# Unread products behind arrivals, two weight splits moved, and normed rows written in halves, in a four-layer cross-attention kernel

## Chip, cores and metric

The program runs on the 8 cores of one Trainium2 chip. Each core takes one batch element; nothing passes between them. The time of a run is that of the slowest core, in device microseconds. Engines are called PE (TensorE, matmul), DVE (VectorE), ACT (ScalarE), POOL (GpSimd) and SP (SyncE, which here only issues DMAs).

## What is computed

Per batch element, `x` (112 x 512) passes through four cross-attention layers whose context (375 x 512) stays the same:

```python
# L0, L3 (latent): keys and values from concat(ctx, x); 16 heads of 32
q = x @ q_w + q_b;  kv = concat(ctx, x) @ kv_w + kv_b
attn = softmax(where(mask, q @ k / 32, -inf)) @ v
y = rmsnorm(attn @ out_w + out_b + x) ;  x = gelu(y @ w1 + b1) @ w2 + b2 + x
# L1: twice layernorm + attention with 16 heads of 128 and one bias key/value, then an MLP
# L2: layernorm + attention (16 heads of 32), then layernorm + MLP
x = x + attention(layernorm(x), ctx) ;  x = x + gelu(layernorm(x) @ w1 + b1) @ w2 + b2
```

All weights are float32. Products whose precision matters are made from three: each operand is split into a rounded high part (fp32r) and the remainder, and hi*hi + hi*lo + lo*hi are added in the bank.

## The kernel before

**Units of weights.** All weights are cut into units of 128 x 2048 (1 MB), named by use and group: `("k", g)`, `("v", g)`, `("q", g)`, `("o", g)` for the attention groups g = 0 (L0), 1 to 8 (L1's two attentions), 9 (L2) and 10 (L3), and `("w1", m, u)`, `("w2", m, u)` for MLP m. SP brings each in two halves of 512 KB (the first keys in four quarters) into one of 12 slots of SBUF, in the order of first use. `place_units` gives each unit its slot ahead of time; SP waits until the slot's last owner has been read. A unit that is split also takes a second slot for its high part ("HIGH").

**Splits.** A split of a piece is ACT's copy of it to the high slot (L749) and DVE's subtraction in place (L889), 128 x 1024 each. `k`, `v`, `o` and `w2` units are split; `q` and `w1` units are used as they are, in full fp32.

**One list sets the order.** `make_plan` writes out a list of items; every engine walks through the same list and issues its own part of each item, so an item's place sets its place on all engines' queues. `split` has a part on ACT and one on DVE. `boundary(i, between, behind)` is the passage between stages: `add` (DVE adds the product to the residual), `layernorm` (DVE statistics, POOL's power of -1/2 at L541, DVE's normed row `z`, L1015 or L1017), then `between`, unread products (`warm`, L562, the identity times itself), `turn_h` (PE transposes the row at L672 into four chunks; ACT writes chunks 0 and 1 of `hT`, DVE 2 and 3), again unread products, then `behind`. The query and the first MLP layer read the chunks in the order 0, 2, 1, 3 and wait for each half of their weights (`query`, L602).

**Softmax stretches.** `wide_attention(g, fillers)` treats groups 0, 9 and 10: eight pairs of heads n, each with `turn` (PE transposes the probabilities of two heads, L630; ACT copies them to `turned`), `norm` of pair n+1 (DVE, L970, L974), `scores` of n+3 (PE L618; DVE masks and takes the extreme, L962) and `exps` of n+2 (ACT L808), then `fillers[n]`, and after each second pair `out` (PE, three products) and `pv` (PE L651) with ACT's and DVE's copies into `O`. The splits of `v(10)` are fillers 0 and 2 of group 9's stretch, those of `o(10)` are fillers 0 and 2 of group 10's.

**The start.** PE multiplies the identity 34 times into bank `T_B` as soon as POOL has made it, then waits for the splits of the context and the first keys. Keys are made in 12 products per chunk of 128 columns (four chunks of k, three products each); two chunks stand ahead of the first query, 24 products.

Of the kernel before, what the change touches and what calls it, by code (L numbers as in the profile page):

```python
# [23 lines left out]
ALU = mybir.AluOpType  # L24
# [3 lines left out]
B, LQ, LC, D = 8, 112, 375, 512  # L28
# [52 lines left out]
for _n, _k in VECTORS:  # L81
# [3 lines left out]

WARM = {("start", 0): 34, ("norm", 7): 12, **{("norm", i): 4 for i in (0, 1, 2, 3, 4)}, **{("h", i): 3 for i in range(8)},
        ("turn", 9, 0): 2, ("turn", 9, 1): 2, ("turn", 9, 2): 1, ("turn", 10, 0): 1, ("turn", 10, 1): 1, ("scores", 9): 3}
# [7 lines left out]
def make_plan():  # L95
# [13 lines left out]
    def put(*items):  # L109
        plan.extend(items)  # L110
# [4 lines left out]
    def split(unit, pieces=(0, 1)):  # L115
        put(*[("split", unit, i) for i in pieces])

    def pair(kind, g, n):
# [72 lines left out]

    put(("warm", "start", 0))

# [24 lines left out]
    mlp(1, [("o", 9)])  # L218
    boundary(4, [("values", 9, 1)], [("query", 9)])
    v_10, o_10 = both(("v", 10)), both(("o", 10))  # L220
    put(*pair("scores", 9, 0), *pair("exps", 9, 0), ("other queries", 9), ("values", 9, 2), *pair("norm", 9, 0))
    put(*pair("scores", 9, 1), *pair("exps", 9, 1), ("warm", "scores", 9), *pair("scores", 9, 2))
    wide_attention(9, [[v_10[0]], [], [v_10[1]], [], [], [("values", 10, 0)], [], []], [("values", 10, 1)])
    boundary(5, [("values", 10, 2)])
    mlp(2, [("k", 10)])

    boundary(6, [], [("x_split", 1), ("query", 10), ("keys", 10, 0), ("keys", 10, 1)])
    put(*pair("scores", 10, 0), *pair("exps", 10, 0), ("other queries", 10), ("keys", 10, 2), *pair("norm", 10, 0))
    put(*pair("scores", 10, 1), *pair("exps", 10, 1), ("values", 10, 3), *pair("scores", 10, 2))
    wide_attention(10, [[o_10[0]], [("keys", 10, 3)], [o_10[1]], [], [], [], [], []])  # L230
    boundary(7)
# [20 lines left out]

READS = ("keys", "values", "query", "out", "fc1", "fc2")

UNITS, SPLITS, SPLIT_AT, LAST_READ = [], [], {}, {}
for _item in PLAN:
    _u = _item[1] if _item[0] in ("split", "load") else unit_of(_item) if _item[0] in READS else None
    if _u is not None and _u not in UNITS:
        UNITS.append(_u)
    if _item[0] == "split" and _u not in SPLITS:  # L260
        SPLIT_AT[_u] = sum(pieces_of(u) for u in SPLITS)
        SPLITS.append(_u)
    if _item[0] in READS:
        LAST_READ[_u] = _item
# [4 lines left out]
for _i, _item in enumerate(PLAN):  # L269
    _u = _item[1] if _item[0] in ("split", "load") else unit_of(_item) if _item[0] in READS else None  # L270
    if _u is not None:
        FIRST.setdefault(_u, _i)
DONE = {_u: PLAN.index(LAST_READ[_u]) if LAST_READ[_u] else PLAN.index(("split", _u, 1)) for _u in UNITS}
AHEAD = 6


def place_units():
# [4 lines left out]
    idle, taken, owner, nth = list(range(SLOTS)), {}, [None] * SLOTS, 0  # L282
    splits = {PLAN.index(("split", u, 0)): u for u in SPLITS if u[0] != "ctx"}

# [78 lines left out]
def program(nc, ctx_d, xt_d, x_d, w_d, vec_d, rows_d, value_rows_d, mask_int_d, mask_bool_d, out_d):  # L363
    with ExitStack() as st:
# [187 lines left out]
        def _(pe):  # L552
# [111 lines left out]
            def turn_h(item, i):  # L664

                src = x if NORMS[i][0] == "turn" else z
                if NORMS[i][0] == "turn":
                    pe.wait_ge(added, i + 1)
                else:
                    pe.wait_ge(normed, POWERED.index(i) + 1)  # L670
                for k in range(KC):
                    last = pe.transpose(half_bank((PV_B, O_B), k), src[0:LQ, k * P:(k + 1) * P], ident[0:LQ, 0:LQ])  # L672
                    if k % 2 == 1:
                        last.then_inc(h_mm, 1)
# [22 lines left out]
            def warm(item, where, *which):  # L697

                count = WARM.get((where, *which), 0)
                if where in ("turn", "scores"):  # L700
                    users = [u for u in KV_USERS if PLAN.index(u) < PLAN.index(item)]
                    pe.wait_ge(*kv_free(users[-2]))
                    warm_up(KV_B[len(users) % 2], count)
                    return
                if where != "start":
                    old = [u for u in T_USERS if PLAN.index(u) < PLAN.index(item)][-1]
                    pe.wait_ge(*tq_free(old, 0))
                warm_up(T_B, count)
# [33 lines left out]
        def _(act):  # L742
# [113 lines left out]
            for item in PLAN:  # L856
                if item[0] == "split":
                    split(item, *item[1:])
# [27 lines left out]
        def _(dve):  # L886
# [112 lines left out]
            def layernorm(item, i):  # L999
# [13 lines left out]
                dve.wait_ge(powered, POWERED.index(i) + 1)  # L1013
                if kind == "rms":
                    dve.tensor_scalar(z[0:LQ, :], src[0:LQ, :], rstd[0:LQ, 0:1], None, ALU.mult).then_inc(normed, 1)  # L1015
                else:
                    dve.tensor_scalar(z[0:LQ, :], src[0:LQ, :], mean, rstd[0:LQ, 0:1], ALU.subtract, ALU.mult).then_inc(normed, 1)  # L1017

# [35 lines left out]
            for item in PLAN:  # L1054
                if item[0] == "split":
                    split(item, *item[1:])
# [109 lines left out]
```

## Time and profile before

| | |
|---|---|
| median of 3 runs | 523.1 us (522.83 to 523.39) |
| the profiled execution's own time | 523.27 us |
| its span on the slowest core (core 2) | 521.3 us |
| spans of the other cores | 517.4 to 521.1 us |
| PE / weight loads / DVE / ACT / POOL busy, core 2 | 96 / 83 / 59 / 56 / 3% |
| mean DMA rate | 162 GB/s |

The span runs from the first to the last instruction of a core; 2.0 us of the execution's time lie around it. Busy PE time counts overlapping matmuls whose ends are modelled, so 96% does not say that PE works at its peak. Times in the rows below count from the start of the core's span. A wait in square brackets is the idle time of the engine ahead of the row and what ended it. PE's unread and full-fp32 products show two records each.

### The profile page before, as it was taken

To read this page: it belongs to the slowest core of one execution; us is meant where nothing else is said; L and a number is where in the kernel's file an instruction comes from. 1 tells how busy PE (TensorE), PEld (TensorE's weight loads), DVE (VectorE), ACT (ScalarE), POOL (GpSimd) and SP (SyncE) were. 2 spreads that over 40 slices of the span, in tenths; PEclk is the share of its full clock that TensorE was granted. 3 is DMA by queue.
4 is the path that set the end of the run, shared out by engine and by line. 5 is a ranking of instruction groups with operands and counts; after the bars stand their busy time and mean duration, and the time that the engine had idled before them with its cause. 6 is when DMAs were issued, how large, how long until landed. Compare 5 with 4: busy or idle time off the path is not lost.

```text
span 521.3 us, 9212 instructions; the slowest of 8 cores (517.4 to 521.3 us)
## 1 busy us (share of the span) xinstructions
PE 500.8 (96%) x3424; PEld 433.7 (83%) x3424; DVE 310.1 (59%) x684; ACT 294.0 (56%) x640; POOL 17.2 (3%) x38
## 2 busy tenths in 40 slices
PE   7899999999989999999999999999999999999897
PEld 7767789888969999988989989898876697876785
DVE  2486834766575656755564656637668365388372
ACT  2358745564465646745565655646458465279371
POOL 2000000010000000010000000000000000000000
PEclk9899999999999999999999999999999999999999
DMA  7998247991420725473080734768990069920000
GB/s 183 280 257 321 88 152 202 294 291 68 153 90 1 234 90 176 150 213 128 1 288 35 220 105 157 248 180 248 332 311 16 9 186 302 334 94 2 2 1 18
DMA packets 24394, 84.21 MB, mean 162 GB/s; under 512 B 3040, under 2 KB 3824, under 8 KB 24352
## 3 DMA queue, kind: packets, MB, share of 16 engines
q1 hardware_dynamic: 22848, 80.70, 49.6%
q0 software_dynamic: 1216, 2.55, 2.0%
q8 instruction: 29, 0.48, 0.4%
q10 hardware_dynamic: 288, 0.37, 0.3%
q14 instruction: 13, 0.11, 0.1%
HBM read 83.37 MB, written 0.23 MB: 160 GB/s over the span
## 4 chain that ended last, share of the span: by engine, by line
PE 72%; issue 15%; DVE 6%; ACT 3%; DMA 2%; POOL 1%; SPq 0%; POOLq 0%; ACTq 0%
PE bank L555 15%; PE bank L557 14%; PE bank L556 14%; PE bank L684 8%; PE bank L602 6%; PE bank L618 5%; PE bank L630 4%; DVE wsp L889 3%; PE bank L643 3%; DMA raw<-weights 2%; ACT wsp L749 2%; PE bank L562 1%; PE bank L651 1%; PE bank L672 1%; ACT prob L808 1%
## 5 line engine op out<-in xcount | busy, mean ns | idle before, releaser
L889 DVE TENSOR_TENSOR wsp<-raw,wsp 128x1024 fp32r<-128x1024 f32 (+1 forms) x100 | 118.0, 1202 | 38.1 <-ACT wsp L749 37.9
L749 ACT ACTIVATE wsp<-raw 128x1024 fp32r<-128x1024 f32 (+1 forms) x100 | 101.2, 1040 | 13.6 <-PE bank L557 12.7
L555 PE MATMUL bank<-ctx,wsp 128*128 128x376 f32 (+1 forms) x176 | 64.5, 366 | 3.7 <-DVE wsp L889 3.7
L556 PE MATMUL bank<-ctx,wsp 128*128 128x376 f32 (+1 forms) x176 | 60.9, 346 | 0.0
L557 PE MATMUL bank<-ctx,wsp 128*128 128x376 f32 (+1 forms) x176 | 60.8, 346 | 0.0
L684 PEld LDWEIGHTS bank<-hT,raw 128*128 128x128 f32 x512 | 58.7, 192 | 0.8
L684 PE MATMUL bank<-hT,raw 128*128 128x112 f32 x512 | 58.9, 275 | 0.0
L555 PE MATMUL bank<-wsp,ctx 128*128 128x512 f32 (+3 forms) x140 | 57.5, 411 | 0.8 <-DVE wsp L889 0.8
L557 PE MATMUL bank<-wsp,ctx 128*128 128x512 f32 (+3 forms) x140 | 55.2, 395 | 0.0
L556 PE MATMUL bank<-wsp,ctx 128*128 128x512 f32 (+3 forms) x140 | 55.0, 393 | 0.0
L749 ACT ACTIVATE V<-bank 128x512 f32<-128x512 f32 (+3 forms) x35 | 20.9, 597 | 47.0 <-PE bank L557 47.0
L618 PE MATMUL bank<-K,Q 32*112 32x488 f32 (+2 forms) x240 | 45.9, 374 | 1.1 <-issue 0.8
L602 PE MATMUL bank<-hT,raw 128*128 128x112 f32 x352 | 41.0, 275 | 0.0
L602 PEld LDWEIGHTS bank<-hT,raw 128*128 128x128 f32 x352 | 40.3, 192 | 0.1
L555 PEld LDWEIGHTS bank<-ctx,wsp 128*128 128x128 f32 x176 | 33.5, 190 | 7.3 <-issue 6.2
L630 PE MATMUL bank<-ident,prob 112*128 112x112 f32 (+3 forms) x272 | 36.5, 263 | 3.0 <-DVE prob L974 2.1
L630 PEld LDWEIGHTS bank<-ident,prob 112*128 112x128 f32 (+3 forms) x272 | 29.4, 142 | 9.4 <-issue 6.0
L890 DVE SCALAR_TENSOR_TENSOR K<-bank,vec,K 128x375 fp32r<-128x375 f32 (+2 forms) x44 | 27.5, 625 | 15.0 <-ACT K L750 15.0
L618 PEld LDWEIGHTS bank<-K,Q 32*112 32x112 f32 (+1 forms) x240 | 27.9, 172 | 9.9 <-issue 3.0
L808 ACT ACTIVATE prob<-prob,low 112x488 f32<-112x488 f32 (+1 forms) x48 | 31.8, 672 | 7.6 <-DVE low L962 7.6
L557 PEld LDWEIGHTS bank<-ctx,wsp 128*128 128x128 f32 x176 | 33.6, 191 | 1.2
L556 PEld LDWEIGHTS bank<-ctx,wsp 128*128 128x128 f32 x176 | 33.6, 191 | 1.0
(96 smaller groups left out, 767.5 us busy)
## 6 DMA issues: line engine op xcount, KB each, us to landing
raw<-weights SPq DMA_DIRECT2D x150, 512.0 KB, 7.9
brow<-bias_rows POOLq DMA_DIRECT2D x9, 224.0 KB, 7.0
raw<-weights SPq DMA_DIRECT2D x4, 256.0 KB, 11.7
raw<-ctx_t SPq DMA_DIRECT2D x2, 375.0 KB, 8.2
hT<-x_t ACTq DMA_DIRECT2D x1, 224.0 KB, 6.0
x<-x_rows POOLq DMA_DIRECT2D x1, 224.0 KB, 12.2
out<-x SPq DMA_DIRECT2D x1, 224.0 KB, 2.3
mask_i<-mask_int POOLq DMA_DIRECT2D x1, 164.1 KB, 10.6
```

What stands on the lines that cost most here:

```text
L555: pe.matmul(out, lhs(HI), rhs(HI), start=start, stop=False)
L556: pe.matmul(out, lhs(HI), rhs(LO), start=False, stop=False)
L557: return pe.matmul(out, lhs(LO), rhs(HI), start=False, stop=stop)
L602: last = pe.matmul(half_bank((T_B, Q_B), c), w[:, k, c * P:(c + 1) * P], hT[:, k, :], start=k == H_ORDER[0], stop=k == H_ORDER[-1])
L618: last = pe.matmul(S_B[S_USERS.index(user) % 2][0:LQ, 0:L.cols], Q[r, a, c * LQ:(c + 1) * LQ], K[r, slot, b, 0:L.cols], start=(a, b) == (H ...
L630: last = pe.transpose((T_B, Q_B)[n][0:m, t * LQ:(t + 1) * LQ], prob[0:LQ, score_row(g, SCORE[g, c] + j), t0:t0 + m], ident[0:LQ, 0:LQ])
L643: last = pe.matmul(PV_B[:, 0:LQ], V[0:m, g % 2, t, c * P:(c + 1) * P], PT[0:m, CHUNK[g, c] % 2, t * LQ:(t + 1) * LQ], start=t == 0, stop=t ...
L684: last = pe.matmul(b[:, c * LQ:(c + 1) * LQ], w[:, k, c * P:(c + 1) * P], hT[:, k, :], start=k == H_ORDER[0], stop=k == H_ORDER[-1])
L749: return act.activation(dst, src, ACT.Copy, scale=scale)
L808: act.activation(row, src, ACT.Exp, bias=low[0:LQ, n % 8:n % 8 + 1], scale=-1.0, accum_out=den[0:LQ, n % 8:n % 8 + 1]).then_inc(s_exp, 1)
L889: return dve.tensor_tensor(dst, src, hi.bitcast(F32), ALU.subtract)
L890: return dve.scalar_tensor_tensor(dst, src, bias, hi.bitcast(F32), ALU.add, ALU.subtract)
```

## The change

- `WARM`: the 34 unread products at the start become 18, and two new lots follow: 6 once the second half of the context has arrived, 5 once the first quarter of the first keys has. PE waits for the arrival ahead of each lot.
- `v(10)`: ACT's two pieces (`split hi`) now stand in boundary 4 between `layernorm` and `values(9, 1)`, DVE's two (`split lo`) behind `turn_h`, ahead of query 9. Group 9's stretch has no split left.
- `o(10)`: its two splits stand ahead of the first two keys chunks of group 10, in boundary 6. Group 10's stretch has none left.
- As a unit is ranked by its first use, v(10) is brought ahead of q(9), and `place_units` gives 13 units another slot: q(9) takes the slot behind w2(1,0), v(10) that behind w1(1,1); w2(2,2) takes q(9)'s slot; high parts move likewise (v(10)'s behind w2(1,3), o(10)'s behind q(10)).
- DVE writes the normed row in two halves of 256 columns and counts each; PE's transposes of chunks 0 and 1 wait for the first, those of 2 and 3 for the second.

```diff
-WARM = {("start", 0): 34, ("norm", 7): 12, ...
+WARM = {("start", 0): 18, ("ctx", 0): 6, ("k", 0): 5, ("norm", 7): 12, ...
...
+    def halves(kind, unit):
+
+        return [("split " + kind, unit, piece) for piece in (0, 1)]
...
-    put(("warm", "start", 0))
+    put(("warm", "start", 0), ("warm", "ctx", 0), ("warm", "k", 0))
...
-    boundary(4, [("values", 9, 1)], [("query", 9)])
-    v_10, o_10 = both(("v", 10)), both(("o", 10))
+    boundary(4, [*halves("hi", ("v", 10)), ("values", 9, 1)], [*halves("lo", ("v", 10)), ("query", 9)])
+    o_10 = both(("o", 10))
...
-    wide_attention(9, [[v_10[0]], [], [v_10[1]], [], [], [("values", 10, 0)], [], []], [("values", 10, 1)])
+    wide_attention(9, [[], [], [], [], [], [("values", 10, 0)], [], []], [("values", 10, 1)])
...
-    boundary(6, [], [("x_split", 1), ("query", 10), ("keys", 10, 0), ("keys", 10, 1)])
+    boundary(6, [], [("x_split", 1), ("query", 10), o_10[0], ("keys", 10, 0), o_10[1], ("keys", 10, 1)])
...
-    wide_attention(10, [[o_10[0]], [("keys", 10, 3)], [o_10[1]], [], [], [], [], []])
+    wide_attention(10, [[], [("keys", 10, 3)], [], [], [], [], [], []])
...
-                else:
-                    pe.wait_ge(normed, POWERED.index(i) + 1)
                 for k in range(KC):
+                    if NORMS[i][0] != "turn" and k % 2 == 0:
+                        pe.wait_ge(normed, 2 * POWERED.index(i) + k // 2 + 1)
                     last = pe.transpose(half_bank((PV_B, O_B), k), src[0:LQ, k * P:(k + 1) * P], ident[0:LQ, 0:LQ])
...
-                if where != "start":
+                if where in ("ctx", "k"):
+                    pe.wait_ge(*in_raw((where, 0), where == "ctx"))
+                elif where != "start":
...
-                if kind == "rms":
-                    dve.tensor_scalar(z[0:LQ, :], src[0:LQ, :], rstd[0:LQ, 0:1], None, ALU.mult).then_inc(normed, 1)
-                else:
-                    dve.tensor_scalar(z[0:LQ, :], src[0:LQ, :], mean, rstd[0:LQ, 0:1], ALU.subtract, ALU.mult).then_inc(normed, 1)
+                for half in (slice(0, D // 2), slice(D // 2, D)):
+                    if kind == "rms":
+                        dve.tensor_scalar(z[0:LQ, half], src[0:LQ, half], rstd[0:LQ, 0:1], None, ALU.mult).then_inc(normed, 1)
+                    else:
+                        dve.tensor_scalar(z[0:LQ, half], src[0:LQ, half], mean, rstd[0:LQ, 0:1], ALU.subtract, ALU.mult).then_inc(normed, 1)
```


What this does to the queues, at the places that matter. PE at the start, with the semaphores it waits for; before:

```order
L562 MATMUL bank<-ident 128x128 [waits masks_cleared,constants]
L562 MATMUL bank<-ident 128x128 x33
L555 MATMUL bank<-ctx,wsp 128x488 [waits weights_split,x_split]
L556 MATMUL bank<-ctx,wsp 128x488
L557 MATMUL bank<-ctx,wsp 128x488
```

and now:

```order
L572 MATMUL bank<-ident 128x128 [waits masks_cleared,constants]
L572 MATMUL bank<-ident 128x128 x17
L572 MATMUL bank<-ident 128x128 [waits unit_in0_half1]
L572 MATMUL bank<-ident 128x128 x5
L572 MATMUL bank<-ident 128x128 [waits first_keys_in0]
L572 MATMUL bank<-ident 128x128 x4
L565 MATMUL bank<-ctx,wsp 128x488 [waits weights_split,x_split]
```

Five unread products fewer in all, and 11 of those left stand behind two new waits (`unit_in0_half1` is the context's second half, `first_keys_in0` the first quarter of the keys).

ACT from boundary 4 into L2's softmax stretch (`V<-bank` is the copy of a values tile, `wsp<-raw` a split's high part); before:

```order
L745 ACT_TABLE_LOAD
L745 ACTIVATE warm<-zero 128x1
L749 ACTIVATE V<-bank 128x512
L750 ACTIVATE hT<-bank,vec 128x112 x2
L750 ACTIVATE prob<-bank,vec 128x112 x4
L808 ACTIVATE prob,den<-prob,low 112x375 x2
L749 ACTIVATE V<-bank 119x512
L808 ACTIVATE prob,den<-prob,low 112x375 x2
L749 ACTIVATE turned<-bank 128x336 x2
L808 ACTIVATE prob,den<-prob,low 112x375 x2
L749 ACTIVATE wsp<-raw 128x1024
L749 ACTIVATE turned<-bank 128x336 x2
```

and now:

```order
L757 ACT_TABLE_LOAD
L757 ACTIVATE warm<-zero 128x1
L761 ACTIVATE wsp<-raw 128x1024 x2
L761 ACTIVATE V<-bank 128x512
L762 ACTIVATE hT<-bank,vec 128x112 x2
L762 ACTIVATE prob<-bank,vec 128x112 x4
L820 ACTIVATE prob,den<-prob,low 112x375 x2
L761 ACTIVATE V<-bank 119x512
L820 ACTIVATE prob,den<-prob,low 112x375 x2
L761 ACTIVATE turned<-bank 128x336 x2
L820 ACTIVATE prob,den<-prob,low 112x375 x2
L761 ACTIVATE turned<-bank 128x336 x2
```

The split between the exponentials and the turned copies is gone (the second, further on, as well), and both pieces stand ahead of the values copy and of `hT`.

DVE at the same boundary, from the normed row to the residual; before:

```order
L1012 TENSOR_SCALAR rstd<-moments 112x1
L1017 TENSOR_SCALAR prob<-x,moments,rstd 112x512
L1037 TENSOR_SCALAR hT<-bank,vec 128x112 x2
L947 CAST Q<-prob 128x112
L889 TENSOR_TENSOR Q<-prob,Q 128x112
```

and now:

```order
L1024 TENSOR_SCALAR rstd<-moments 112x1
L1030 TENSOR_SCALAR prob<-x,moments,rstd 112x256 x2
L1050 TENSOR_SCALAR hT<-bank,vec 128x112 x2
L901 TENSOR_TENSOR wsp<-raw,wsp 128x1024 x2
L959 CAST Q<-prob 128x112
L901 TENSOR_TENSOR Q<-prob,Q 128x112
```

The row is written by two instructions, and the two subtractions stand ahead of the first query cast.

ACT from query 10 into L3's softmax stretch; before:

```order
L750 ACTIVATE prob<-bank,vec 128x112 x4
L750 ACTIVATE K<-bank,vec 128x488 x2
L808 ACTIVATE prob,den<-prob,low 112x488 x2
L750 ACTIVATE K<-bank,vec 128x488
L808 ACTIVATE prob,den<-prob,low 112x488 x2
L749 ACTIVATE V<-bank 112x512
L749 ACTIVATE turned<-bank 128x448 x2
L808 ACTIVATE prob,den<-prob,low 112x488 x2
L749 ACTIVATE wsp<-raw 128x1024
L749 ACTIVATE turned<-bank 128x448 x2
L808 ACTIVATE prob,den<-prob,low 112x488 x2
```

and now:

```order
L762 ACTIVATE prob<-bank,vec 128x112 x4
L761 ACTIVATE wsp<-raw 128x1024
L762 ACTIVATE K<-bank,vec 128x488
L761 ACTIVATE wsp<-raw 128x1024
L762 ACTIVATE K<-bank,vec 128x488
L820 ACTIVATE prob,den<-prob,low 112x488 x2
L762 ACTIVATE K<-bank,vec 128x488
L820 ACTIVATE prob,den<-prob,low 112x488 x2
L761 ACTIVATE V<-bank 112x512
L761 ACTIVATE turned<-bank 128x448 x2
L820 ACTIVATE prob,den<-prob,low 112x488 x2
```

The first piece stands between the query and the first keys copy, the second between the two keys copies.

## Rows read from the trace of the kernel before

**Rows 1.** Spans and granted clocks of the cores: core 2 and core 5.

```profile
core 2: 521.3 us, clock 0.996
...
core 5: 519.3 us, clock 0.999
```

**Rows 2.** Timeline, core 2, start. Columns: start us, us, engine, line, operation, count [idle <- releaser].

```profile
2.10 9.31 PE L562 MATMUL bank<-ident 128*128 128x128 f32 x68 [2.10 <-DVE bank L1051]
...
11.58 0.83 ACT L749 ACTIVATE ctx<-raw 128x752 fp32r<-128x752 f32 x1 [3.81 <-DMA raw<-ctx_t]
...
13.66 2.60 ACT L749 ACTIVATE wsp<-raw 128x512 fp32r<-128x512 f32 x4 [0.78 <-DMA raw<-weights]
...
15.16 0.48 PE L555 MATMUL bank<-ctx,wsp 128*128 128x488 f32 x1 [3.74 <-DVE wsp L889]
...
22.09 3.72 PE L602 MATMUL bank<-hT,raw 128*128 128x112 f32 x32
```

**Rows 3.** Windows, core 2: length, PE, PEld, DVE, ACT, POOL busy, clock, DMA share, GB/s.

```profile
15.50:18.80 3.30, 3.30 (x10) 2.69 (x9) 1.84 (x8) 0.68 (x2) 0.00 (x0) 0.50 1.02 151
```

**Rows 4.** Timeline of PE, core 5, start.

```profile
13.98 0.46 PE L555 MATMUL bank<-ctx,wsp 128*128 128x488 f32 x1 [2.05 <-DVE wsp L889]
...
19.38 0.37 PE L602 MATMUL bank<-hT,raw 128*128 128x112 f32 x2
20.01 0.36 PE L602 MATMUL bank<-hT,raw 128*128 128x112 f32 x1 [0.26 <-DMA raw<-weights]
```

**Rows 5.** Timeline of PE, core 2, L2's softmax stretch.

```profile
389.07 0.81 PE L630 MATMUL bank<-ident,prob 112*128 112x112 f32 x6
389.72 0.62 PE L562 MATMUL bank<-ident 128*128 128x128 f32 x4
...
391.42 0.79 PE L651 MATMUL bank<-turned,V 128*32 128x112 f32 x24 [0.38 <-issue]
392.57 0.81 PE L630 MATMUL bank<-ident,prob 112*128 112x112 f32 x6 [0.36 <-DVE prob L974]
...
396.45 0.48 PE L555 MATMUL bank<-wsp,O 128*112 128x512 f32 x1
...
398.05 0.81 PE L630 MATMUL bank<-ident,prob 112*128 112x112 f32 x6
...
399.96 0.81 PE L630 MATMUL bank<-ident,prob 112*128 112x112 f32 x6
```

**Rows 6.** Chain that ended last, core 2, same stretch: start us, us, what.

```profile
389.70 0.95 ACT wsp L749
...
390.67 1.22 DVE wsp L889
```

**Rows 7.** DMA issues, core 2, 7.35 to 7.6 us: KB, us to landing.

```profile
raw<-weights SPq DMA_DIRECT2D x1, 512.0 KB, 14.0
```

**Rows 8.** DMA issues, core 2: at 356.9 (v(10), first half), at 426.9 (o(10), first half).

```profile
raw<-weights SPq DMA_DIRECT2D x1, 512.0 KB, 8.3
...
raw<-weights SPq DMA_DIRECT2D x1, 512.0 KB, 6.7
```

**Rows 9.** Timeline, core 2, boundary 4 and query 9.

```profile
375.17 0.60 ACT L749 ACTIVATE V<-bank 128x512 f32<-128x512 f32 x1 [1.99 <-PE bank L557]
...
379.61 0.22 DVE L947 CAST Q<-prob 128x112 fp32r<-128x112 f32 x1 [2.15 <-ACT prob L750]
...
380.91 0.77 PE L618 MATMUL bank<-K,Q 32*112 32x376 f32 x6
```

**Rows 10.** Timeline of ACT, core 2, L3's softmax stretch.

```profile
473.44 1.05 ACT L749 ACTIVATE wsp<-raw 128x1024 fp32r<-128x1024 f32 x1
```

**Rows 11.** Groups by form of DVE, and who waited for tile rstd (us, times).

```profile
L974 DVE TENSOR_SCALAR prob<-prob,rden 112x376 f32<-112x376 f32 x32 | 13.3, 416 | 1.1
...
L1017 DVE TENSOR_SCALAR prob<-x,moments,rstd 112x512 f32<-112x512 f32 x5 | 2.7, 546 | 3.4 <-POOL rstd L541 3.4
...
  PE bank L672: 1.9, 3
```

More of the change, by code:

```diff
@@ L83 @@
     NV += _k
-WARM = {("start", 0): 34, ("norm", 7): 12, **{("norm", i): 4 for i in (0, 1, 2, 3, 4)}, **{("h", i): 3 for i in range(8)},
+WARM = {("start", 0): 18, ("ctx", 0): 6, ("k", 0): 5, ("norm", 7): 12, **{("norm", i): 4 for i in (0, 1, 2, 3, 4)}, **{("h", i): 3 for i in range(8)},
         ("turn", 9, 0): 2, ("turn", 9, 1): 2, ("turn", 9, 2): 1, ("turn", 10, 0): 1, ("turn", 10, 1): 1, ("scores", 9): 3}
@@ L253, with split_item @@
 READS = ("keys", "values", "query", "out", "fc1", "fc2")
+SPLIT = ("split", "split hi", "split lo")
+def split_item(unit, piece):
+    return ("split", unit, piece) if ("split", unit, piece) in PLAN else ("split hi", unit, piece)
 UNITS, SPLITS, SPLIT_AT, LAST_READ = [], [], {}, {}
 for _item in PLAN:
-    _u = _item[1] if _item[0] in ("split", "load") else unit_of(_item) if _item[0] in READS else None
+    _u = _item[1] if _item[0] in (*SPLIT, "load") else unit_of(_item) if _item[0] in READS else None
     if _u is not None and _u not in UNITS:
         UNITS.append(_u)
-    if _item[0] == "split" and _u not in SPLITS:
+    if _item[0] in SPLIT and _u not in SPLITS:
         SPLIT_AT[_u] = sum(pieces_of(u) for u in SPLITS)
@@ L269 @@
 for _i, _item in enumerate(PLAN):
-    _u = _item[1] if _item[0] in ("split", "load") else unit_of(_item) if _item[0] in READS else None
+    _u = _item[1] if _item[0] in (*SPLIT, "load") else unit_of(_item) if _item[0] in READS else None
     if _u is not None:
         FIRST.setdefault(_u, _i)
-DONE = {_u: PLAN.index(LAST_READ[_u]) if LAST_READ[_u] else PLAN.index(("split", _u, 1)) for _u in UNITS}
+DONE = {_u: PLAN.index(LAST_READ[_u]) if LAST_READ[_u] else PLAN.index(split_item(_u, 1)) for _u in UNITS}
 AHEAD = 6
@@ L282, in place_units @@
     idle, taken, owner, nth = list(range(SLOTS)), {}, [None] * SLOTS, 0
-    splits = {PLAN.index(("split", u, 0)): u for u in SPLITS if u[0] != "ctx"}
+    splits = {PLAN.index(split_item(u, 0)): u for u in SPLITS if u[0] != "ctx"}
     def enough(at, spare, following):
@@ L856, in _ @@
             for item in PLAN:
-                if item[0] == "split":
+                if item[0] in ("split", "split hi"):
                     split(item, *item[1:])
@@ L1054, in _ @@
             for item in PLAN:
-                if item[0] == "split":
+                if item[0] in ("split", "split lo"):
                     split(item, *item[1:])
```

## The prediction

> **What bounds the kernel now.** I read the spans and clocks of the cores first, since the metric is the slowest core. Core 2 takes 521.3 us at a mean clock of 0.996, core 5 takes 519.3 at 0.999 [rows 1]. The page shows TensorE (PE) busy for 96% of the span, so a microsecond is to be had only where PE stands still, runs at its lower clock, or is held back by short waits. I looked for all three.
>
> At the start of core 2, PE multiplies the identity, unread, from 2.10 for 9.31 us, stands idle for 3.74 us, and begins the first keys at 15.16. VectorE's (DVE's) split of the first key weights ends that wait. Their first quarter reaches ScalarE (ACT) at 13.66, the context's second half at 11.58. The query follows at 22.09 [rows 2]. Between 15.5 and 18.8 the granted clock is 0.50, which is 1.2 GHz; the idle time stands right before it [rows 3]. On core 5 the idle time is only 2.05 us. Its 24 key products take 13.98 to 19.38, 5.40 us, where core 2 takes 15.16 to 22.09, 6.93 us, for the same work [rows 2, 4]. The low clock so costs 1.5 us. Behind the query both cores need about 499 us more (521.3 - 22.09 = 499.2; 519.3 - 20.01 = 499.3), so what the start gives is kept to the end [rows 1, 2, 4].
>
> In L2's softmax stretch the starts of `turn` (six transposes) show the rhythm: 389.07, 392.57, one between, 398.05, 399.96. The first of these intervals is 3.50 us, the last is 1.91 [rows 5]. The chain that ended last says why: in the long interval it leaves PE and runs through ACT's split of v(10) for 0.95 us and DVE's for 1.22 us [rows 6].
>
> **1. Unread products behind the arrivals.** Start: 34 products become 18. The profile counts two records for each (34 are x68), and at full clock PE's small products follow each other by 0.11 (a turn's six take 389.07 to 389.72 [rows 5]). The first lot so ends 32 x 0.11 = 3.5 us sooner, at 7.9. Then 6 products (12 records) wait for the context's second half and 5 (10 records) for the first quarter of the key weights. Both waits stand in PE's own line ahead of the keys, but the keys need the splits of the same data, so neither holds anything that could go sooner. At full clock the lots end at 11.6 + 1.3 = 12.9 and 13.7 + 1.1 = 14.8, ahead of 15.16. At half clock they take 22 x 0.22 = 4.9 us and end at the latest at 16.5; the clock came back 3.6 us into core 2's keys, so it should return near 15.2, and the keys then start near 15.8 at full clock.
>
> Core 2's query would then start at 15.16 + 5.40 = 20.6 (or 21.2), not 22.09. But its second chunk of inputs needs the other half of q(0), issued at 7.29 and landed 14.0 later, at 21.3 [rows 7]. What that looks like is on core 5: two records at 19.38, then a wait for the DMA until 20.01 [rows 4]. The third record moves on core 2 from 22.3 to 21.3: **1.0 us gained**, whichever clock the keys start at. Bounds: 1.5 us if q(0) lands sooner, 0 if the new gap (below) costs as much as the old one.
>
> **2. v(10) split ahead of L2's softmax.** Two ACT copies and two DVE subtractions leave the stretch. PE's own work from 389.07 to 399.96: `turn` 0.65 (389.07 to 389.72) four times; unread products and scores together 1.32 (389.72 to 391.42 less the 0.38 idle), of which scores 0.70, so four scores 2.8 and unread products 0.6 + 0.3; pv 1.15 - 0.36 = 0.79 (391.42 to 392.57); out and pv 1.60 (396.45 to 398.05). Together 8.7 of 10.89 us, so 2.2 us is the most that can go [rows 5]. The least is the first interval alone: 3.50 - (0.65 + 1.32 + 0.79) = 0.75. The rest hangs on the softmax chain: with the split gone the same chain shows a turn every 1.9 us where it has no out or pv in it, and the intervals with them are then PE's. I take **1.9 us**, near the upper end, because both engines that were late get back more than PE lacks (2 x 1.05 and 2 x 1.22), and leave 0.3 for scores that still wait for a bank.
>
> In the new place ACT's pair runs after the table load at about 373.2. Its high slot, w2(1,3)'s, is read by then, and v(10) has landed long before: 356.9 + 8.3 = 365.2 for its first half [rows 8]. The pair takes 2.0 us, so ends at 375.2, just when ACT's copy of values(9,1) started, after waiting 1.99 us for PE [rows 9]. Cost nothing; if that cover is gone, up to 0.3. DVE's pair takes 2 x 1.2 = 2.4 us where DVE was idle for 2.15, so the first query cast slips from 379.61 to 379.9 and the 0.5 us of cast and subtraction end near 380.4; scores start at 380.91, behind PE's own query [rows 9]. 0.5 us to spare: nothing. On SP's queue v(10)'s two transfers go ahead of q(9)'s, and q(9) takes v(10)'s former place, so lands near 366, ten microseconds before its query. w2(2,2) takes q(9)'s slot and waits on SP until query 9 is read (380.91), with two units behind it; they are MLP 2's, which begins behind the whole stretch, past 400. Nothing.
>
> **3. o(10) split ahead of L3's softmax.** The first split lay beneath PE's 12 key products. The second holds ACT for 1.05 us from 473.44, ahead of the copies that pv waits for [rows 10]; out's three products (3 x 0.23) stand in PE's line between. 1.05 - 0.7 = **0.35 us**, bounds 0 and 1.05. In the new place ACT has to copy one keys chunk per 12 products, 2.7 us of PE at 5.40/24 each, against 1.05 for a split and under 1 for the copy; the landing is at 426.9 + 6.7 [rows 8], and the slot is q(10)'s, free once the query is read. Nothing.
>
> **4. Rows in halves.** The whole row took 546 ns; a half takes between 273 ns and the 416 ns of a 376-column row, so the last half ends 0 to 0.29 us later than the row did, and only two transposes of about 0.11 follow it, not four. In sum -0.22 to +0.07 us at each place where PE waits for the row: 3 places, 1.9 us [rows 11]. Unread products stand between those transposes and the next layer anyway, so I take 0, bounds -0.5 and +0.2. The rule against this edit is in the Trainium skill, "VectorE: DVE Perf Modes", in the section on the TRN2 errata: many small tiles each pay a fixed latency that a large one pays once, and tiles of 512 elements or more are advised; by its fixed term of about 150 cycles (0.16 us at 0.96 GHz), seven extra instructions would be an estimated 1.1 us if all lay on the path, and the forecast 521.0. The 416 ns row agrees that a fixed part exists, and the sum stands on the rows.
>
> **Sum.** 1.0 + 1.9 + 0.35 + 0 = 3.25 us off the profiled execution's 523.27, which gives 520.0. The median of the runs is 523.1, 0.2 lower, so against it: **519.9**.
>
> **Rivals.**
> A. *The clock falls in the new gap, and the start gives nothing.* PE would stand idle from 7.9 to 11.6, 3.7 us, as long as the gap that cost the clock [rows 2, 3]. The Trainium skill, "TensorE: Matmul & The Clock Gate", Part 1, adds that the change is not timed from the kernel's start but runs on its own, so which core loses its clock can differ from run to run. Then only parts 2 and 3 are left: 523.1 - 2.25 = 520.9. For it: the equal gap. Against: the products behind it bring the clock back before most keys.
> B. *L2's stretch goes over to the softmax chain.* Only the first interval shrinks, 0.75 to 0.8: 523.1 - 1.0 - 0.8 - 0.35 = 521.0. For it: DVE and ACT are both nearly full there. Against: intervals of 1.9 without a split.
> C. *Both, and o(10)'s split was hidden:* 523.1 - 0.8 = 522.3, no change that can be told.
> D. *Slower.* The clock falls at the new gap and stays down through all the keys. The unread products end at 16.5, the 24 key products then take 24 x 0.41 = 9.8 us (twice 0.22 less a little), and the query starts at 26.3: 4.2 later, less 2.25 from parts 2 and 3, gives 525.1. It decides if the clock is not back by about 20. Against it: on core 2 it came back after 3.6 us of work.
>
> **How the numbers follow.** A difference of about 0.2% (1.05 us) is what a measurement of this kernel can tell from none. Forecast 0.58, A 0.16, B 0.13: all faster, 0.87. C 0.10: same. D 0.03: slower. The range takes in A and B with about 0.8 us for their bounds, up to 521.8, and below, 1.6 us under the forecast for a quicker q(0) and a larger part 3: 518.3. C and D stay outside.
>
> **What would show it.** Right: on the slowest core the query's third record right at q(0)'s landing; the granted clock at 1.00 through the keys; turns of L2 never 3.4 us apart, the four intervals at 9.0 in place of 10.9 us; pv of L3 a third of a microsecond sooner. Wrong: 0.50 over the keys, DVE waiting on ACT's exponentials throughout L2's stretch, ACT waiting for v(10)'s landing, or scores(9,0) behind DVE's subtractions.

## The result, and the profile after

| | before | changed |
|---|---|---|
| median of 20 runs, side by side | 523.62 us | 522.72 us |
| ratio, 95% interval | | 0.9965 (0.9951 to 0.9979) |
| the profiled execution's own time | 523.27 us | 522.82 us |
| its span on the slowest core | 521.3 us (core 2) | 520.8 us (core 7) |
| query 1 to the end, that core | 499.2 us | 497.3 us |

Some executions of either kernel are 3% or more longer because the cores of a whole die show a lower clock; all ratios and counts below leave them out. 0.9965 of 523.1 is 521.3: **1.8 us less** (1.1 to 2.6), where 3.2 were forecast. The interval lies below 1, so the change is faster, by little more than half of what was said.

The 12 executions behind the ratio fall into two groups. Six lie between 519.6 and 520.8 us, the other six between 522.1 and 523.0, and in five of the latter the slowest core shows a mean granted clock of 0.993. The profiled execution is one of these. Its cores (span, mean granted clock), the answer to [rows 1]:

```profile
core 0: 518.2 us, clock 0.996
core 1: 516.4 us, clock 1.000
...
core 4: 517.9 us, clock 0.996
...
core 7: 520.8 us, clock 0.993
```

Seven cores end at 518.2 or before. Core 7 is 2.6 us later than any of them. The timeline of its PE at the start answers to [rows 2, 4]:

```profile
2.10 7.67 PE L572 MATMUL bank<-ident 128*128 128x128 f32 x48 [2.10 <-DVE bank L1064]
14.22 2.50 PE L572 MATMUL bank<-ident 128*128 128x128 f32 x10 [4.45 <-DMA raw<-weights]
16.38 0.75 PE L565 MATMUL bank<-ctx,wsp 128*128 128x488 f32 x1
16.93 0.61 PE L566 MATMUL bank<-ctx,wsp 128*128 128x488 f32 x1
...
20.16 0.38 PE L565 MATMUL bank<-ctx,wsp 128*128 128x488 f32 x1
...
23.48 0.71 PE L612 MATMUL bank<-hT,raw 128*128 128x112 f32 x5
```

The first row holds two lots, 36 and 12 records: the context's second half had landed at 7.96, when the first lot ended, so the second lot ran straight behind it and was used up at 9.77. Nothing was left for the time until the first quarter of the key weights came, and that was 14.2 on this core. PE stood idle for 4.45 us. The windows of this core, with the columns of [rows 3], show what that did:

```profile
9.80:13.20 3.40, 0.00 (x0) 0.00 (x0) 0.53 (x1) 0.00 (x0) 0.57 (x2) 1.00 0.85 99
13.30:14.20 0.90, 0.00 (x0) 0.00 (x0) 0.00 (x0) 0.00 (x0) 0.00 (x0) 0.50 0.96 361
...
14.30:20.00 5.70, 5.70 (x19) 5.09 (x20) 3.15 (x9) 2.42 (x4) 0.00 (x0) 0.50 1.05 341
20.20:23.00 2.80, 2.80 (x14) 2.40 (x13) 0.99 (x2) 0.67 (x1) 1.05 (x2) 1.00 1.01 332
```

The granted clock falls to 0.50 (1.2 GHz) inside the idle time, near 13.3, and is back near 20.1: 6.8 us in all. Beneath it lie the third lot and 9 of the 24 key products. Two prices can be read off. First, the lot itself: 10 records take 2.50 us at this clock, and the keys start behind them at 16.38. ACT and DVE had the first key piece split well before, on the same core:

```profile
14.20 2.90 ACT L761 ACTIVATE wsp<-raw 128x512 fp32r<-128x512 f32 x4 [4.92 <-DMA raw<-weights]
...
14.86 2.20 DVE L901 TENSOR_TENSOR wsp<-raw,wsp 128x512 fp32r<-128x512 f32 x3 [4.54 <-ACT wsp L761]
```

On core 2 before, the keys started 1.50 us behind ACT's first row (13.66 and 15.16 [rows 2]); 14.20 + 1.50 is 15.70. The unread products, meant to fill a wait, made the keys wait 0.7 us more. Second, the keys: 24 products from 16.38 to 23.48 are 7.1 us, where 5.4 is their time at full clock, 1.7 us lost. Together 2.4 us; without them the query would start at an estimated 21.1 and the core end at 518.4, beside the others. The second half of q(0), which was to set the query's third record in the forecast, had landed at 20.98 on this core, so it held nothing here.

On cores 0 and 4 the clock fell too, but in the first new gap (7.8 to 11), as the prediction had described it. PE's timeline on core 4:

```profile
2.10 5.72 PE L572 MATMUL bank<-ident 128*128 128x128 f32 x36 [2.10 <-DVE bank L1064]
10.93 1.99 PE L572 MATMUL bank<-ident 128*128 128x128 f32 x12 [3.11 <-DMA raw<-ctx_t]
13.08 2.48 PE L572 MATMUL bank<-ident 128*128 128x128 f32 x10 [0.16 <-DMA raw<-weights]
15.24 0.55 PE L565 MATMUL bank<-ctx,wsp 128*128 128x488 f32 x1
15.62 0.39 PE L566 MATMUL bank<-ctx,wsp 128*128 128x488 f32 x1
```

There the two lots stood beneath the low clock and the keys ran at the full one: from their second product on, each follows the last by 0.22. Core 4 lost only what the last lot held: its keys could have started near 13.04 + 1.50 = 14.5 (13.04 is the landing of the first key quarter) and started at 15.24, 0.7 us later, and the core ended at 517.9.

Behind the first query the picture is that of the forecast. L2's stretch on core 7, the answer to [rows 5]:

```profile
388.47 0.81 PE L640 MATMUL bank<-ident,prob 112*128 112x112 f32 x6
...
390.37 0.81 PE L640 MATMUL bank<-ident,prob 112*128 112x112 f32 x6
...
392.27 0.79 PE L661 MATMUL bank<-turned,V 128*32 128x112 f32 x24
392.99 0.81 PE L640 MATMUL bank<-ident,prob 112*128 112x112 f32 x6
...
394.67 0.81 PE L640 MATMUL bank<-ident,prob 112*128 112x112 f32 x6
395.47 1.13 PE L628 MATMUL bank<-K,Q 32*112 32x376 f32 x6
...
398.13 0.81 PE L640 MATMUL bank<-ident,prob 112*128 112x112 f32 x6
...
399.65 0.81 PE L640 MATMUL bank<-ident,prob 112*128 112x112 f32 x6
```

The turn that stood at 389.07 before is the one at 390.37 here, and the four intervals behind it are 2.62, 1.68, 3.46 and 1.52, together 9.28 us in place of 10.89 (3.50, 2.03, 3.45 and 1.91). The 3.50 of the first has become 2.62, and nothing has gone from the third, in which PE's scores take 1.13, where others of the stretch take 0.77. So the sign "turns of L2 never 3.4 us apart" held for the first interval and not for the third.

Boundary 4 took the moved split at no cost that shows. On core 6 (rows of ACT, DVE and PE, the answer to [rows 9]) ACT's pair ends before the values copy, which no longer waits, and DVE's pair lies beneath PE's query:

```profile
370.90 1.99 ACT L761 ACTIVATE wsp<-raw 128x1024 fp32r<-128x1024 f32 x2
...
372.99 0.60 ACT L761 ACTIVATE V<-bank 128x512 f32<-128x512 f32 x1
373.28 0.60 POOL L547 DMA_DIRECT2D brow<-bias_rows  x1
373.35 0.74 DVE L1030 TENSOR_SCALAR prob<-x,moments,rstd 112x256 f32<-112x256 f32 x2 [0.69 <-POOL rstd L551]
...
375.07 3.72 PE L612 MATMUL bank<-hT,raw 128*128 128x112 f32 x32
375.20 2.35 DVE L901 TENSOR_TENSOR wsp<-raw,wsp 128x1024 fp32r<-128x1024 f32 x2
...
378.72 0.77 PE L628 MATMUL bank<-K,Q 32*112 32x376 f32 x6
```

Query 9 to the first scores is 3.65 us here. On the same core before it was 3.66:

```profile
377.07 3.72 PE L602 MATMUL bank<-hT,raw 128*128 128x112 f32 x32
380.73 0.60 PE L618 MATMUL bank<-K,Q 32*112 32x376 f32 x3
```

### The profile page after: what moved, and what is told of

Read it like the earlier page. It is cut to its first block, busy times and chain, and to the rows that moved or that the text cites. A ratio compares the mean times of both kernels' runs of the same rounds, so it can differ in the third digit from the quotient of the medians.

```text
span 520.8 us, 9199 instructions; the slowest of 8 cores (516.3 to 520.8 us)
## 1 busy us (share of the span) xinstructions
PE 500.7 (96%) x3414; PEld 433.8 (83%) x3414; DVE 311.7 (60%) x691; ACT 294.4 (57%) x640; POOL 16.4 (3%) x38
## 4 chain that ended last, share of the span: by engine, by line
PE 73%; issue 15%; DVE 5%; ACT 3%; DMA 2%; POOL 0%; SPq 0%; POOLq 0%; ACTq 0%
PE bank L565 15%; PE bank L567 14%; PE bank L566 14%; PE bank L694 8%; PE bank L612 6%; PE bank L628 5%; PE bank L640 4%; PE bank L653 3%; DVE wsp L901 3%; DMA raw<-weights 2%; PE bank L572 2%; ACT wsp L761 2%; PE bank L661 1%; PE bank L682 1%; DVE low L971 0%
## 5 line engine op out<-in xcount | busy, mean ns | idle before, releaser
L761 ACT ACTIVATE wsp<-raw 128x1024 fp32r<-128x1024 f32 (+1 forms) x100 | 101.1, 1040 | 18.0 <-PE bank L567 12.7
L565 PEld LDWEIGHTS bank<-ctx,wsp 128*128 128x128 f32 x176 | 33.6, 191 | 3.5 <-issue 2.4
L572 PE MATMUL bank<-ident 128*128 128x128 f32 x190 | 28.4, 301 | 6.5 <-DMA raw<-weights 4.4
L567 PEld LDWEIGHTS bank<-ctx,wsp 128*128 128x128 f32 x176 | 33.6, 191 | 1.2
## 6 DMA issues: line engine op xcount, KB each, us to landing
raw<-weights SPq DMA_DIRECT2D x4, 256.0 KB, 12.7
mask_i<-mask_int POOLq DMA_DIRECT2D x1, 164.1 KB, 12.7
```

The lines of the kernel that those rows point to most:

```text
L565: pe.matmul(out, lhs(HI), rhs(HI), start=start, stop=False)
L567: return pe.matmul(out, lhs(LO), rhs(HI), start=False, stop=stop)
L572: pe.matmul(bank[:, 0:P], ident[:], ident[:], start=True, stop=True)
L761: return act.activation(dst, src, ACT.Copy, scale=scale)
```

## The experiments

Part by part, the time from query 1 to the end was compared between traces by laying PE's records side by side, in order, on all cores. That takes out the start. Single cores scatter by 0.1 to 0.3 us in it (in the changed kernel seven gained 1.95 to 2.14 us and one 1.64), so the figures over the cores are good to about 0.1 us. For the start itself the ratios are needed, as it differs from execution to execution. All edits are against the changed kernel. Where an expectation names a theory by a letter, T is that the start's loss lies in the granted clock and that one lot which lasts to the first keys keeps it; U that the splits in L2's stretch cost something by the clock as well; V that transfers further back in the queue delay the first ones.

### The old start under the new rest

```diff
-WARM = {("start", 0): 18, ("ctx", 0): 6, ("k", 0): 5, ...
+WARM = {("start", 0): 34, ...
-    put(("warm", "start", 0), ("warm", "ctx", 0), ("warm", "k", 0))
+    put(("warm", "start", 0))
```

> The changed kernel with the old start: 34 unread products, no lot behind the context or the keys. Theory T: the moved splits and the halves give 2.0 us behind the first query (499.2 to 497.2 us from the query's first record to the end on every core), and the new start gives on average nothing, because in about half of the executions some core's clock falls in the new gaps and stays at 0.5 over the keys. So this kernel is as fast as the changed one on average: ratio to before 0.996, 521.1 us, and its slowest core is one whose mean clock is 0.996 (one stretch of 3.4 us at 0.5), never 0.993. Rival R (the new start gives its forecast 1 us, and only late landings hid it in the runs seen): this kernel is 1 us slower than the changed one, ratio 0.998.

Measured: ratio to before 0.9966 (0.9945 to 0.9987). The changed kernel has 0.9965. Query 1 to the end is 497.2 us. So parts 2 to 4 of the change bring all that can be measured. The two ratios by themselves leave the start about 1.3 us either way. The changed kernel's own result is narrower: its 1.8 us (1.1 to 2.6) less the 2.0 us of the other parts leave the start a gain of -0.2 us, between -0.9 and +0.6, and the 1.0 us of the forecast lies outside.

Two things did not come as expected. The slowest core was at 0.992 in two of the nine executions (523.2 and 524.0 us), which T had ruled out for the old start. And the slowest core of the traced execution (core 1, 519.4) lost its time at the query and not at the keys: PE waited there for the second half of q(0), which landed at 20.6, and the clock fell at 21.9.

### The new start alone

All of parts 2, 3 and 4 undone (`v_10` and `o_10` back in the stretches, the row in one piece).

> The kernel before with the new start alone (18, 6 behind the context, 5 behind the first keys), splits and rows as before. T: ratio to before 1.000 within 0.0015, executions in two groups about 2.5 us apart, the upper with a core at mean clock 0.993; query to end 499.2 on all cores. R: ratio 0.998, no core at 0.993 among the slowest.

Measured: 0.9986 (0.9967 to 1.0006), and 499.2 from query 1 to the end, as before, on the cores whose clock did not fall in it. Not distinguishable from no change, nor from 1 us. The two groups that T expected did not show: the seven executions lie between 522.1 and 524.7, and the slowest core is at 0.992 in one of them. Its profiled execution ended late (524.73) for two reasons that are no part of the start's design. The second half of q(0) landed at 22.4 on core 6. And the clock fell on that core in L2's stretch (windows of core 6):

```profile
396.50:400.30 3.80, 3.80 (x35) 2.42 (x34) 3.18 (x10) 2.03 (x8) 0.00 (x0) 0.57 0.00 0
390.00:396.00 6.00, 5.17 (x57) 3.81 (x56) 5.46 (x20) 5.64 (x15) 0.00 (x0) 1.00 0.17 68
```

PE was busy for 5.17 of the 6.0 us up to 396, with short waits between, and the clock fell to 0.50 at 397.0.

At the start of the same execution the clock fell on cores 2 and 5, at 12.7 and 12.1, behind a gap of only 1.8 us, while cores 0 and 3 kept it through gaps of 2.1 and 2.5 us. The length of the gap alone does not tell which core loses its clock.

### One lot of 44, unbroken

```diff
-WARM = {("start", 0): 18, ("ctx", 0): 6, ("k", 0): 5, ...
+WARM = {("start", 0): 44, ...
```

and no lots behind arrivals. It ends between 13.6 and 14.9 on the traced cores, whatever arrives.

> The changed kernel with one unbroken start of 44 unread products and no lots behind arrivals, so that PE is never idle for over 3 us on any core ahead of its keys. T: no core shows 0.5 between its first rise and the end of the keys (mean clock 0.999 or 1.000 on all undisturbed cores), and every execution lies where the quicker half of the changed kernel's do: 519.6 to 520.8 us, ratio to before 0.9945. R: as e1, 0.998, since the clock is not what holds the start.

Measured: **0.9942** (0.9922 to 0.9961), and in the five executions behind it no core has a mean clock under 0.999. Measured again on another chip:

> The long start with all parts once more (the same kernel as e3_long_start). T: ratio 0.994 to 0.9955, almost no core below 0.9985, slowest core 518 to 519.2 us. It is 0.7 us or more faster than the changed kernel (0.9965). Rival: 0.9965, as the changed kernel.

Measured: 0.9940 (0.9921 to 0.9959), six executions of 520.1 to 520.9, no core under 0.998. This version beats the kernel before by 3.1 us. Against the change it is some 1.3 us ahead in both measurements, but the intervals overlap (theirs end at 0.9961 and 0.9959, the change's begins at 0.9951), so that part is likely and not shown. The lot has a price on early cores: on core 4 the keys landed at 11.05 and started at 13.56, where core 3 of the kernel before, with the same landing, started them at 12.57. Early cores are not the slowest, so it doesn't show in the time.

### One gap in place of two

```diff
-WARM = {("start", 0): 18, ("ctx", 0): 6, ("k", 0): 5, ...
+WARM = {("start", 0): 18, ("k", 0): 5, ...
```

with PE waiting for the keys alone.

> The changed kernel with the 6 products behind the context taken out (18 at the start, 5 behind the first keys): the gap is made longer on purpose, from 7.8 or at most 10.2 us to the keys' arrival at 11 to 14. T: clocks fall on nearly every core with late keys, the 10 records behind the keys' arrival run at half clock and hold the first keys back, and the slowest core is at 0.993 in most executions: 522.3 us or more, slower than e1 by 1 us or more, ratio 0.998 to 1.000. R: no slower than the changed kernel.

Measured: 0.997 (0.9953 to 0.9986), the same as with both lots. I had expected it about 1 us slower than the old start, at 0.998 to 1.000; the middle does not bear that out, though 0.998 lies inside the interval. The clock fell on far more cores, in 52 of 64 core executions, and in 7 of 8 executions the slowest core was at 0.993. Its cores:

```profile
core 0: 518.2 us, clock 0.997
core 1: 517.4 us, clock 0.997
core 2: 517.5 us, clock 0.997
...
core 7: 519.1 us, clock 0.993
```

The mean clock isn't the price. On core 1 it was low from 13.34 to 16.75, beneath the keys, but these had started at 13.17, and the 1.5 us or so that it cost were there to spare: the core ends at 517.4. On core 7 it was low from 11.50 to 18.33, but the keys started at 14.84, so idle time and unread products took the first 3.3 us of it; the keys lost 1.6 us and the core ends at 519.1, where core 7 of the changed kernel, at the same mean, ends at 520.8. The keys lost about the same on all three, 1.6 to 1.7 us. What sets their ends apart is when the keys could start: 13.17, 14.84 and 16.38. So a low clock counts by what lies under it, and hurts the metric where the keys are late on the same core.

### The long lot alone

The old rest (v(10), o(10) and the rows as before) with the lot of 44.

> The kernel before with its 34 unread products made 44 in one unbroken lot, nothing else changed. T (the start's microsecond is there, and it is the clock's): no core at 0.5 ahead of the end of its keys, ratio to before 0.998 (1.0 us), query to end 499.2 us; with the changed kernel's other parts (2.0 us) this adds up to the 0.9942 of the long start with the moved splits. Rival (the late landing of the query's weights sets the slowest core, not the clock): ratio 1.000.

Measured: 0.9995 (0.9975 to 1.0015). The 0.998 that T wanted lies inside the interval, but the middle does not bear it out, and the trace shows another limit. PE of its slowest core, and two windows:

```profile
2.10 11.88 PE L572 MATMUL bank<-ident 128*128 128x128 f32 x88 [2.10 <-DVE bank L1064]
...
19.11 0.37 PE L612 MATMUL bank<-hT,raw 128*128 128x112 f32 x2
22.04 1.87 PE L612 MATMUL bank<-hT,raw 128*128 128x112 f32 x11 [2.56 <-DMA raw<-weights]
```

```profile
18.00:22.00 4.00, 1.48 (x8) 1.13 (x6) 1.14 (x3) 0.67 (x1) 1.05 (x2) 1.00 1.03 374
23.00:26.30 3.30, 3.30 (x18) 3.30 (x18) 0.49 (x2) 0.60 (x2) 0.00 (x0) 0.50 0.99 221
```

The keys ran early and at full clock, two records of the query with them, and then PE waited 2.56 us for the second half of q(0), which landed at 22.0 on this core. Behind the wait the clock fell, at 22.97. A start that keeps its clock reaches the query between 18.9 and 20.6 and so meets the transfer's own lateness; over all traces that half landed between 17.6 and 22.4. How much the long lot gives by itself is left open: over the new rest it shows 1.3 us against the old lot (0.9942 and 0.9940 against 0.9966, intervals that overlap), over the old rest about nothing.

### v(10) alone, o(10) alone, halves alone

Each over the old start with the other parts undone, one traced execution each.

> The kernel before with v(10)'s splits moved, nothing else. T: the whole gain lies between query 9 and the end of L2's softmax stretch, 1.5 us on every core (the forecast said 1.9), query to end 497.7. Rival (half of it comes from the rows in halves or the new slots): under 1.2 us.

> The kernel before with o(10)'s splits moved, nothing else. T: 0.2 us between L3's fourth turn and its end, nothing elsewhere, query to end 499.0 (the forecast said 0.35). Rival (it gives up to 1.05): 498.2.

> The kernel before with the normed rows in halves, nothing else. T: 0.13 us at boundary 1, about 0.06 each at boundaries 5 and 7, nothing at the others, 0.25 in all (the forecast said 0). Rival (the fixed part of seven more instructions shows on the path): slower by 0.2 or more.

Measured from query 1 to the end, against before:

| | forecast | alone | single time |
|---|---|---|---|
| v(10) moved | -1.9 | -1.59 | 520.89 us |
| o(10) moved | -0.35 | -0.21 | 523.03 us |
| rows in halves | 0 | -0.25 | 522.86 us |
| sum | -2.25 | -2.05 | |
| all three, in the changed kernel | | -2.02 | |

The parts add up. All of v(10)'s gain lies in L2's stretch. With o(10) moved PE is 0.72 us ahead at 475, but at the next pv (476.7) it waits, and 0.5 of it is given back:

```profile
475.77 0.40 PE L567 MATMUL bank<-wsp,O 128*112 128x512 f32 x1
476.66 0.98 PE L661 MATMUL bank<-turned,V 128*32 128x112 f32 x32 [0.49 <-issue]
```

(PE of core 6, o(10) alone.) Of the halves' 0.25, 0.13 lies at one boundary (near 112 us) and 0.07 and 0.06 at two others (near 417 and 487 us). These are three places, as many as those where PE waits for the row in [rows 11].

### What the long lot and each part are worth together

> The kernel before with 44 unread products at the start and v(10)'s splits moved, the rest as before. Theory U (some cores lose their clock for 3.4 us within L2's softmax stretch as long as PE waits there for the splits, seen at 394 to 400 us on three of 40 traced cores with the splits there and on none of 40 without): no core at a mean clock below 0.9985 but where the query's weights land late, ratio to before 0.995 (1.6 us from the stretch, 0.8 from the start). Rival (the stretch's clock is chance and costs nothing): ratio 0.9965, and 0.997 on as many cores as in e11.

> The kernel before with 44 unread products at the start, o(10)'s splits moved and the rows in halves, v(10)'s splits left in L2's stretch. U: cores at 0.997 or 0.995 in about half of the executions, ratio 0.999 (0.45 us from the two parts, little from the start). Rival: ratio 0.9975.

Long lot with v(10) moved: 0.9952 (0.9936 to 0.9968). Long lot with o(10) and halves, v(10) in the stretch: 0.9983 (0.9968 to 0.9998). The difference, 0.0031, is 1.6 us, give or take 1.2. In the traces v(10) gives 1.59 and the other two parts 0.46, so 1.1 us of it is the parts' own; the 0.5 us left lies well inside the noise, and U isn't needed for the time. The clock does fall in L2's stretch on 3 of the 48 traced cores that still had the split there (two of the new start alone, one of halves alone), which cost each of these 1.0 to 1.2 us, and on none of the 64 without it. Core executions with a mean clock below 0.9985 were 11 of 96 with the split and 5 of 96 without. That points U's way and is too few to show it.

Five ratios now hold the long lot. Taking from each what its other parts gave in the traces (2.02, 2.02, 1.59, 0.46 and 0) leaves 1.0, 1.1, 0.9, 0.4 and 0.3 us for the lot, an estimate, each good to about 1 us.

### Later transfers held back

```diff
+                if unit == ("v", 0):
+                    sp.wait_ge(first_k_in[0], 16)
```

over the old start: SP issues v(0) only when the first keys are in.

> The changed kernel's moved splits and halves with the old 34 unread products, and SP holds v(0) and all units behind it until the first quarter of the first keys has landed. V (late landings on the cores that share the memory's rate set the slowest core as much as the clock does): first keys land by 12 and the query's second half by 18 to 19 on every core, in place of up to 14.2 and 22.4; no idle gap ahead of the keys over 2 us; ratio 0.993, 519.5 us. Rival (the held units come late in their turn, v(0) after 26 us): PE waits for v(0) and its splits, ratio 0.997 or worse.

Measured: 0.9954 (0.9940 to 0.9969), not to be told from the 0.9966 of the same kernel without the hold. The landings are no earlier: in its profiled execution the first keys came at 13.89 on core 1, which waited again and lost its clock, and q(0)'s second half at 20.7. V wanted 12 for the first keys and 18 to 19 for q(0)'s second half, on every core, and is not borne out (the latest landing of that half in each of the other traces is 20.8 to 22.4). What makes one core's first weights come at 11.2 and another's at 14.2 stays open.

## Why the prediction was wrong

**The bound** was read rightly: the start and the softmax stretches held what there was to gain, and query 1 to the end fell by 2.0 us.

**Part 1, the start, is the step that failed.** It forecast -1.0 us, and the runs give nothing that can be seen: changed kernel 0.9965, old start under the same rest 0.9966, and a gain of -0.2 us (-0.9 to +0.6) when the other parts' 2.0 are taken from the changed kernel's 1.8. I priced one new gap, 7.9 to 11.6, with the arrivals of core 2 before: context at 11.58, keys at 13.66 [rows 2]. I didn't ask what happens on a core whose context is early and whose keys are late. There the context's lot is spent at once, and the gap lies between it and the keys: 9.77 to 14.2 on core 7. The old lot ended between 11.35 and 12.81 on the cores before; on such a core it would have left PE idle for 2.9 to 4.4 us and held nothing. The changed kernel leaves 4.45 and then the lot.

The old start would not have saved that core either. Over 48 traced cores with the old start the clock fell on seven, after 2.2 to 3.7 us of idle time, and the keys then took 6.9 us. From 15.70 that puts core 7's query at an estimated 22.6; it was 23.48. So of the 2.4 us some 1.5 are what the new start failed to give there, and 0.9 what it added.

A core at a mean clock of 0.992 or 0.993 was there in 5 of 63 executions of the kernel before that ran beside the experiments and in 2 of 9 of the old start under the new rest; with the new start it was there in 5 of 12 (changed kernel) and 2 of 7 (new start alone). The trace of core 7 shows how the gap and the lot cost it 2.4 us; that the other slow executions went the same way is inferred from their clocks, as only one execution of each kernel was traced.

The step "the clock came back 3.6 us into core 2's keys" failed with it. I took that one duration for the price of a fall; on core 7 the low clock lasted 6.8 us and took in the keys.

The bound "at the latest at 16.5" for the end of the lots was nearly right: core 7's keys started at 16.38. But I had the keys run at full clock from there. The end of a lot was also set against 15.16, when core 2's keys started, and not against the split of its own core, so the 0.7 us by which the lot itself held the keys stood in no term.

Where the fall comes in the first gap, the keys are spared as I said: on core 4 the low clock lies under unread products and the keys run at the full one. The lower group of executions, 519.6 to 520.8, lies around the forecast of 519.9; none of them was traced, so that their starts went that way is inferred from their clocks. The cap on the gain, q(0)'s landing, was no limit on the slowest core: it came at 20.98 and the query at 23.48.

**Rival A** came near in time, 520.9 against 521.3 (B's 521.0 was as near, without its mechanism), and is half right in its mechanism: a gap took what the start gave, but the second one. Where the clock fell behind the gap it named (cores 0 and 4) it cost 0.7 us at most, through the lot. **Rival D**, a clock down through the keys, was given 0.03 for the whole result. Something near it happened to one core in 5 of 12 executions, with the clock back at 20 and not later. The sign "0.50 over the keys" was there on that core. What my chance lacked was the count of cores: 6 of the 96 cores of those executions are at 0.993, but the slowest of eight is the result, so a mishap that is rare on a core is common in the metric.

The Trainium skill, "TensorE: Matmul & The Clock Gate", Part 1, says that the changes of clock run on their own and aren't aligned with the kernel. The traces agree: in one execution the clock fell at 11.94, 11.99 and 13.29 on three cores, in that of the one gap 2.3 to 5.1 us after PE had fallen idle, and the core that was lowest differed from one execution to the next.

**Part 2, v(10):** -1.6 for -1.9. The mechanism was right, the size off: the third of the four intervals, out and pv, kept its 3.46 us, where the terms of PE's own work in it (turn 0.65, scores 0.70, out and pv 1.60) come to 2.95. The 9.0 forecast for the four became 9.28. What makes the scores of that interval late and long stays open. Rival B didn't occur: the second and fourth intervals shrank as well.

**Part 3, o(10):** -0.2 for -0.35, inside its bounds; half a microsecond of what was won goes to the pv behind it.

**Part 4, halves:** -0.25 for 0, inside its bounds. A half takes 411 ns, at the upper end of what I allowed, but the two overlap and take 0.73 us together, against 0.55 for the whole row (core 6):

```profile
110.93 0.73 DVE L1030 TENSOR_SCALAR prob<-x,moments,rstd 112x256 f32<-112x256 f32 x2 [0.69 <-POOL rstd L551]
```

The Trainium skill, "VectorE: DVE Perf Modes", section on the TRN2 errata, advises against such small tiles, each of which pays a fixed latency. The 0.18 us that the two halves take more agree with it. The 1.1 us that I estimated from its fixed term did not come about. PE does not wait for the pair: on core 6 its transposes start at 111.39, while the second half is being written (110.93 to 111.66).

**The costs put at nothing** held: query 9 to scores is 3.65 us as before, and nothing waited for v(10), for q(9) or for w2(2,2) in the parts that PE's records show.

**The range** ended at 521.8, and the ratio's 521.3 lies within it; the plain median of 20 runs, 522.7, does not, nor does the upper group of executions (522.1 to 523.0). A case like core 7's costs 2.4 us, and the range took in 1.0 us for a start that gives nothing, and no more.

## What to carry to other kernels

Of the starts tried here, one unbroken lot of unread products that lasts to the latest arrival did best (0.994 twice, no core under 0.998). A lot behind an arrival is spent when it comes early, and holds up real work when it runs at half clock. Work out such a fill for every pair of early and late arrivals on one core, not for the core that was slowest in one trace: a low clock on 6 of 96 cores set the time of 5 of 12 executions here.

A split taken out of a stretch where ACT and DVE are full paid back in that stretch alone and can be priced interval by interval; here the interval with both PE's out and its pv in it gave nothing.

## What the runs showed of the hardware

- The low clock lasted 3.4 us on most cores on which it fell (15.46 to 18.87 on core 2 before, 22.97 to 26.38 in the long lot alone) and 6.8 us on two, core 7 of the changed kernel (13.29 to 20.11), where PE was busy without a break for the last 5.7 us, and core 7 of the one gap (11.50 to 18.33).
- First transfers differ between the cores of one execution (the changed kernel's): first keys at 11.3 to 14.2 us, the context's second half at 8.0 to 11.1, and the two aren't late together. Core 7 had the earliest context of all and the latest keys.
- The clock can fall in the middle of the kernel as well: at 397.0 on core 6 of the new start alone, with PE busy for 5.2 of the 6 us up to 396.
